# Down products in halves of 256 columns, raw weight slices fetched in two parts, and a low rank part moved by one slice

## The diff under test

It does three things. First, in tiles of four the down product of a (slice, output block) pair becomes two products of 256 columns, the second half of the columns ahead of the first; each half waits for its own half of the hidden values, for which a new semaphore `hid2_ok` is counted. Second, SyncE waits for the up and gate split, issues the transfers of up and gate, then waits for the down split and issues the down transfer. Third, in tiles of three and two the low rank product and the outputs of the tile before come one slice later, the last output after slice 7 and ahead of its down product.

```diff
-            def load_plain(e, j):
+            def load_plain(e, j, down_free=lambda: None):
                 ...
                 sp.dma_start(w_raw[:, j % 2, W_UP:W_PLAIN], we[e, j, :, UP:DOWN]).then_inc(landed, 16)
+                down_free()
                 sp.dma_start(w_raw[:, j % 2, W_DOWN:W_ROW], we[e, j, :, DOWN:BIAS]).then_inc(landed, 16)
...
             def raw_free(t, j):
-                sp.wait_ge(wa_ok, NJ * t + j + 2)
-                sp.wait_ge(wd_ok, NJ * t + j + 2)
+                split = sp.snap(NJ * t + j + 2)
+                sp.compute_val(split)
+                sp.wait_ge(wa_ok, split)
                 sp.wait_ge(table_ok, 1)
+                def down_free():
+                    sp.wait_ge(wd_ok, split)
+                    sp.wait_ge(table_ok, 1)
+                return down_free
...
-            def down_part(t, n, j, d):
-                if j == 0:
+            def down_part(t, j, d, half):
+                if j == 0 and half:
                     pe.wait_ge(y_f_ok, DC * (t - 1) + d + 1)
+                w, x = slice(d * P, (d + 1) * P), slice(half * HALF, (half + 1) * HALF)
+                ins = product(y_ps[d][:, x], d_hi[:, j % DRING, w], d_lo[:, j % DRING, w],
+                              hid_hi[:, j % 2, x], hid_lo[:, j % 2, x], j == 0 and half == 1, True, True)
...
                 def downs(chunks):
-                    for n in chunks:
-                        ...
-                        if d == 0:
-                            down_wait(d_t, at)
-                        down_part(d_t, G, at, d)
+                    for half in (1, 0):
+                        for n in chunks:
+                            ...
+                            if d == 0 and half:
+                                pe.wait_ge(wd_ok, NJ * d_t + at + 1)
+                                pe.wait_ge(hid2_ok, NJ * (d_t - 1) + at + 1)
+                            elif d == 0:
+                                pe.wait_ge(hid_ok, NJ * d_t + at + 1)
+                            down_part(d_t, at, d, half)
...
-                    if back is not None and j == 1:
+                    if back is not None and j == 2:
                         lora_a(back, n)
-                    if back is not None and 2 <= j < 2 + DC:
-                        outputs(back, n, j - 2, False)
+                    if back is not None and 3 <= j < 2 + DC:
+                        outputs(back, n, j - 3, False)
+                if back is not None:
+                    outputs(back, n, DC - 1, False)
                 down(t, n, NJ - 1, back)
```

More of the change, by code:

```diff
@@ L201, in build @@
         silu2_ok, hid2_f_ok, hid2_hi_ok = sem("silu2_ok"), sem("hid2_f_ok"), sem("hid2_hi_ok")
+        hid2_ok = sem("hid2_ok")
         y_f_ok, yt_ok = sem("y_f_ok"), sem("yt_ok")
@@ L361, in sums_of, with load_blocks @@
                 return count
-            def load_blocks(e, j, sums_count):
+            def load_blocks(e, j, sums_count, down_free):
                 landed = w_in[j % 2]
@@ L422, in lead @@
                     k = j + LOAD
-                    raw_free(0, j)
+                    down_free = raw_free(0, j)
                     if j == 2:
@@ L426, in lead @@
                     if k < NJ:
-                        load_plain(here, k)
+                        load_plain(here, k, down_free)
                     else:
-                        load_blocks(after, k % NJ, sums_after)
+                        load_blocks(after, k % NJ, sums_after, down_free)
                     if j == 5:
@@ L460, in whole @@
                         load_plain_layer(1, x_lo, w_lo)
-                    raw_free(t, j)
+                    down_free = raw_free(t, j)
                     if tail and m >= NJ:
-                        load_plain(after, m % NJ)
+                        load_plain(after, m % NJ, down_free)
                     else:
-                        load_blocks(here if m < NJ else after, m % NJ, sums_here if m < NJ else sums_after)
+                        load_blocks(here if m < NJ else after, m % NJ, sums_here if m < NJ else sums_after, down_free)
                     if j == 0 and not first:
@@ L496, in tile @@
                         load_x(t + 1, ahead)
-                    load_plain(here if k < NJ else after, k % NJ)
+                    load_plain(here if k < NJ else after, k % NJ, down_free)
                     if j == 1:
@@ L650, in down_wait, with down_whole @@
                 pe.wait_ge(wd_ok, NJ * t + j + 1)
-            def down_part(t, n, j, d):
-                if j == 0:
+            def down_part(t, j, d, half):
+                if j == 0 and half:
                     pe.wait_ge(y_f_ok, DC * (t - 1) + d + 1)
+                w, x = slice(d * P, (d + 1) * P), slice(half * HALF, (half + 1) * HALF)
+                ins = product(y_ps[d][:, x], d_hi[:, j % DRING, w], d_lo[:, j % DRING, w],
+                              hid_hi[:, j % 2, x], hid_lo[:, j % 2, x], j == 0 and half == 1, True, True)
+                if j == NJ - 1 and not half:
+                    ins.then_inc(down_ok, 1)
+            def down_whole(t, n, j, d):
                 w = slice(d * P, (d + 1) * P)
@@ L668, in down @@
                 for d in range(DC):
[L669 to L673, removed]
+                    down_whole(t, n, j, d)
             def lora_a(t, n):
@@ L724, in downs @@
                 def downs(chunks):
-                    for n in chunks:
-                        d_t, at, d = (t, n // DC, n % DC) if n >= 0 else (k, NJ - 1, n + DC)
-                        if d == 0:
-                            down_wait(d_t, at)
-                        down_part(d_t, G, at, d)
+                    for half in (1, 0):
+                        for n in chunks:
+                            d_t, at, d = (t, n // DC, n % DC) if n >= 0 else (k, NJ - 1, n + DC)
+                            if first and n < 0:
+                                if half and d == 0:
+                                    down_wait(d_t, at)
+                                if half:
+                                    down_whole(d_t, G, at, d)
+                                continue
+                            if d == 0 and half:
[4 more added lines that the diff above has]
+                            down_part(d_t, at, d, half)
                 for i, j in enumerate(SLICES):
@@ L1043, in tile @@
                         split_y(back, n, range(DC // 2, DC))
-                    if back is not None and j == 2:
+                    if back is not None and j == 3:
                         split_a(back, n)
-                    if back is not None and 3 <= j < 3 + DC:
-                        drain_output(back, n, j - 3, o_ps)
+                    if back is not None and 4 <= j < 3 + DC:
+                        drain_output(back, n, j - 4, o_ps)
                     if j == NJ - 1:
@@ L1055, in tile @@
                             split_x(t + 1, n, c)
+                if back is not None:
+                    drain_output(back, n, DC - 1, o_ps)
                 split_y(t, n, range(DC // 2))
@@ L1287, in split_hid_halves @@
                 dve.wait_ge(hid2_hi_ok, r + 1)
-                nc.vector.tensor_tensor(hid_lo[:, j % 2, HALF:N], gate[:, j % 2, HALF:N], hid_hi[:, j % 2, HALF:N],
-                                        ALU.subtract)
+                low(hid_lo[:, j % 2, HALF:N], gate[:, j % 2, HALF:N], hid_hi[:, j % 2, HALF:N], hid2_ok)
                 dve.wait_ge(hid_hi_ok, NJ * t + j + 1)
```

## What the kernel has to compute

```python
# first layer, weights of expert argmax(cond): H = 1024, D = 512
up = einsum('bsd,bhd->bsh', x, wu) + bu
gate = einsum('bsd,bhd->bsh', x, wg) + bg
hidden = silu(up) * gate
x = x + einsum('bsh,bdh->bsd', hidden, wd) + bd
# second layer: D -> D, and 8 adapters of rank 16
out = einsum('btc,oc->bto', x, W_base) + b_base
h = einsum('btc,erc->bter', x, As)
x = x + out + 2.0 * einsum('bter,eor,be->bto', h, Bs, cond)
```

## Baseline

| | before |
|---|---|
| median of 3 runs | 2593.29 us |
| the profiled execution, its own time | 2595.62 us |
| its span | 2593.8 us |
| TensorE (PE) busy | 2548.6 us, 98% |
| weight loads (PEld), over the matmuls | 2395.8 us, 92% |
| VectorE (DVE) busy | 1970.7 us, 76% |
| ScalarE (ACT) busy | 1536.9 us, 59% |
| matmuls | 17912 |
| matmuls into y_ps with 512 columns | 2592 |

### Its profile

The page is one execution under the profiler, slowest core; times in us unless marked ns, Lnnn a source line. Parts: engine busy times, 40 slices in busy tenths (PEclk is TensorE's granted clock), DMA queues, the critical chain, the costliest instruction groups (busy, mean ns, idle before and its releaser), DMA issues.

```text
span 2593.8 us, 56262 instructions
## 1 busy us (share of the span) xinstructions
PE 2548.6 (98%) x17912; PEld 2395.8 (92%) x17912; DVE 1970.7 (76%) x3235; ACT 1536.9 (59%) x2892; POOL 427.0 (16%) x580
## 2 busy tenths in 40 slices
PE   6999999999999999999999999999999999999998
PEld 5899999999999999999999999999999999999998
DVE  6888888888888888888888888877888874444555
ACT  3566666666666666666666666666666654443454
POOL 3432232222222322222222210000000000000000
PEclk9999999999999999999999999999999999999999
DMA  6866667666677667677667666556556564433454
GB/s 206 289 221 227 239 236 250 226 235 231 231 252 242 226 228 237 235 248 250 219 225 254 235 223 216 173 184 214 189 198 217 173 214 127 123 122 122 143 171 154
DMA packets 273516, 545.11 MB, mean 210 GB/s; under 512 B 69168, under 2 KB 74416, under 8 KB 273328
## 3 DMA queue, kind: packets, MB, share of 16 engines
q1 hardware_dynamic: 251520, 476.46, 54.8%
q0 software_dynamic: 21504, 67.13, 7.3%
q10 hardware_dynamic: 432, 0.80, 0.1%
HBM read 472.95 MB, written 71.30 MB: 210 GB/s over the span
## 4 chain that ended last, share of the span: by engine, by line
PE 90%; DVE 4%; issue 2%; ACT 2%; DMA 1%; SPq 0%; DVEq 0%; ACTq 0%
PE y_ps L608 9%; PE y_ps L610 9%; PE y_ps L609 9%; PE up_ps L608 7%; PE up_ps L610 7%; PE up_ps L609 7%; PE gate_ps L608 6%; PE gate_ps L609 6%; PE gate_ps L610 6%; PE pair_ps L608 6%; PE pair_ps L610 6%; PE pair_ps L609 6%; PE o_ps L608 2%; PE o_ps L610 2%; PE o_ps L609 2%
## 5 line engine op out<-in xcount | busy, mean ns | idle before, releaser
L1175 DVE TENSOR_TENSOR w_lo<-w_raw,w_hi 128x1792 fp32r<-128x1792 f32 (+1 forms) x281 | 515.0, 1833 | 148.3 <-ACT w_hi L849 145.0
L849 ACT ACTIVATE w_hi<-w_raw 128x1792 fp32r<-128x1792 f32 (+1 forms) x281 | 428.5, 1525 | 33.0 <-DMA w_bias<-we_dram 31.2
L608 PE MATMUL y_ps<-hid_hi,d_hi 128*128 128x512 f32 (+2 forms) x1120 | 422.8, 377 | 6.9 <-DVE hid_lo L1175 6.4
L610 PE MATMUL y_ps<-hid_hi,d_lo 128*128 128x512 f32 (+2 forms) x1120 | 420.8, 376 | 0.0
L609 PE MATMUL y_ps<-hid_lo,d_hi 128*128 128x512 f32 (+2 forms) x1120 | 420.3, 375 | 0.0
L608 PE MATMUL up_ps<-x_hi,w_hi 128*128 128x256 f32 (+2 forms) x1328 | 384.6, 290 | 12.4 <-DVE x_lo L1175 10.7
L610 PE MATMUL up_ps<-x_hi,w_lo 128*128 128x256 f32 (+2 forms) x1328 | 383.5, 289 | 0.0
L609 PE MATMUL up_ps<-x_lo,w_hi 128*128 128x256 f32 (+2 forms) x1328 | 383.3, 289 | 0.0
L608 PE MATMUL gate_ps<-x_hi,w_hi 128*128 128x256 f32 (+2 forms) x1120 | 324.8, 290 | 0.8 <-DVE gate L1432 0.8
L609 PE MATMUL gate_ps<-x_lo,w_hi 128*128 128x256 f32 (+2 forms) x1120 | 324.4, 290 | 0.0
L610 PE MATMUL gate_ps<-x_hi,w_lo 128*128 128x256 f32 (+2 forms) x1120 | 324.0, 289 | 0.0
(11 more groups left out here) (209 smaller groups left out, 6166.6 us busy)
## 6 DMA issues: line engine op xcount, KB each, us to landing
w_raw<-we_dram SPq DMA_DIRECT2D x433, 256.0 KB, 2.9
w_raw<-sums SPq DMA_DIRECT2D x208, 512.0 KB, 4.0
w_raw<-we_dram SPq DMA_DIRECT2D x208, 384.0 KB, 4.4
x_raw<-xt_dram SPq DMA_DIRECT2D x130, 256.5 KB
made<-we_dram POOLq DMA_DIRECT2D x64, 512.0 KB, 4.7
sums<-made POOLq DMA_DIRECT2D x256, 128.0 KB, 3.7
out<-late SPq DMA_DIRECT2D x128, 256.0 KB, 2.5
w_hi<-layer SPq DMA_DIRECT2D x105, 256.0 KB, 4.2
```

Source lines behind the costliest of these rows:

```text
L608: nc.tensor.matmul(ps, left_hi, right_hi, start=start, stop=False, skip_group_check=more)
L610: return nc.tensor.matmul(ps, left_lo, right_hi, start=False, stop=stop, skip_group_check=more)
L849: nc.scalar.activation(out, raw, ACT.Copy).then_inc(done, 1)
L1175: nc.vector.tensor_tensor(out, raw, hi, ALU.subtract).then_inc(done, 1)
```

## Expected

The prediction took TensorE to bound the kernel almost everywhere and summed 2593.3 - 3 - 6 - 2 + 1 = 2583 us. It predicted 2584 us, with a range of 2575 to 2597 us.

## Measured

About level: a run takes 0.25% less time than it did.

| | before | after |
|---|---|---|
| median of 10 runs | 2592.34 us | 2585.93 us |
| ratio, 95% interval | | 0.9975 (0.9966 to 0.9985) |
| the profiled execution, its own time | 2595.62 us | 2585.79 us |
| its span | 2593.8 us | 2583.9 us |
| matmuls | 17912 | 20408 |

What follows compares the result with a forecast made beforehand.

Steps and rivals of the forecast that it cites:

- A half matmul costs half: Down products in tiles of four: two 256-column halves, 0.117 us each start to start, cost what one whole did, 0.233 us.
- a microsecond or two: TensorE's stream with 4,992 half matmuls for 2,496 whole: as long within this rounding allowance; the sum adds 1 us.
- The wait for the hidden values in tiles of four: Down product's wait for the hidden values' low part, a small piece of 8.5 us idle: 3 us won over 26 tiles.
- The first tile of two: Weights set its pace; fetching up and gate ahead wins about 1.5 us on four pairs of slices, 6 us.
- The later low rank part: It fills the wait ahead of a small tile's last down product: about 2 us over six tiles, an estimate.
- The way to slower: In down products, doubled weight loads don't keep pace: 5 ns more a half, 25 us, less 11 us won: 2607 us.

## Review

### Why the prediction was right in direction and range and wrong in the size of two terms

The measured 2585.93 us lies 2 us from the predicted 2584 us (its sum came to 2583), on the side that was forecast. The gain is 6.4 us where the terms came to 10 us, and that the time is as close as this is in part luck: the first tile of two was priced about 3 us too high by the traces, the low rank part about 1 us too low, and the kernel before is 1 us faster in ten runs than in the three that the sum started from. Step by step:

- **A half matmul costs half.** The prediction set aside the longer records (0.28 us for 256 columns, 0.40 us for 512) and took the distance from start to start. This held: 2,496 more matmuls, and tiles of four take 78.13 us each against 78.26 us. By the Trainium skill, "TensorE: Matmul & The Clock Gate", section "Back-to-back issue gap", the distance of isolated matmuls at full clock is columns / 2.4 + 2.5 ns; an estimate from it is 109 and 216 ns. The trace has 117 and 232.5 ns and decides the size; the proportion, two halves against a whole, agrees to within 2 ns. The allowance of "a microsecond or two" was small: by the mean distances the halves cost 3.3 to 3.7 us.
- **The wait for the hidden values in tiles of four: 3 us predicted.** Halves alone gave a ratio of 0.9987, 3.4 us, with an interval from 1 to 5.7 us; but the changed kernel with whole down products in place of halves loses only 0.05%, within the intervals (0.9980 against 0.9975). The mechanism is shown: late starts of down products behind `hid_lo`, the low part of the hidden values, fall from 7.3 to 1.1 us with halves alone, and with halves that wait for both parts of the hidden values there is no gain at all, ratio 1.0006. What the traces show of the rest is the dearer pair of halves and a pause of TensorE that is 0.6 us longer at the end of the tiles of four, with a fall of the clock behind it in two of four profiles. The mean granted clock is 0.999 in 7 of 10 executions of the whole change and in 2 of 11 without halves, and where it falls there, the tile behind the pause takes 1.5 us more; that this is what eats up the halves' gain is likely and not shown. How much of the gain is left in the whole change, from nothing to 3 us, stays open.
- **The first tile of two: 6 us predicted.** This is the term that was mis-sized. The prediction found 10.0 us from one split of down weights to the next but one, about 1.5 us more than TensorE needs, and took it for all four pairs of slices. In the same tile two of the six such distances are over 10 us and the other four are 8.4 to 8.8 us; TensorE was idle for 5.4 us of the whole tile, less than the 6 us to be won. It also read 3.5 us of idle time as the next tile's, of which 3.0 us are this tile's own wait ahead of its last down product. With the fetch in two parts the tile takes 50.0 to 50.2 us, in all three profiles with it. The size came from one profile in which the tile took 54.05 us and pulled a stretch at half clock behind it; in four other profiles with the fetch in one part it took 51.7 to 52.7 us. The tile gains about 2 us, and with up to 0.7 us in the next the fetch is worth under 3 us by the traces. To this comes the clock: its mean is 0.999 in 28 of 53 executions of the kernel before, which then took 2 to 3 us longer, and in none of 8 with the fetch alone. The ratio of the fetch alone, 0.9979 (0.9969 to 0.9989), is too wide to say more.
- **The later low rank part: 2 us predicted.** It gave about 2.8 us: 0.75 us in each of three tiles of two and 0.6 us in the second tile of three, 0.11% by the times. The prediction had named the right wait, the last down product's, and underrated it, but not in all six tiles: in the third and fourth tiles of three the wait went and the tile stayed at 63.5 us, since its other matmuls start 1.1 ns farther apart, for a reason that stays open.
- **The way to slower**, weight loads that don't keep pace at 5 ns more a half, did not come: the distance grew by under 1 ns a half, with weight loads busy for 97% of the span.

The main cause of the measured 0.25% is the small tiles, less than a fifth of the time: the fetch and the later low rank part together, without halves, took the kernel from 2592.47 to 2586.20 us, ratio 0.9980 (0.9971 to 0.9989). The tiles of four, 75% of the time, had little to give, since by its records TensorE was already at work in all but 0.5% of it. The parts alone add up to 0.45%, more than the 0.25% of the whole, but each has an uncertainty of about 0.1%. By the tiles in the traces they add up to about 7 us, within the interval of the whole (3.9 to 8.8 us): 2.1 to 2.8 us for the fetch, 2.8 us for the low rank part, and for the halves an estimate of 1.7 us, from tiles of four that are 0.09 us shorter in the mean of three kernels with halves than in the mean of four with whole products, 25 times, less the 0.6 us of the pause.

### What to carry to other kernels

Read what a matmul costs from start to start and not from its record, and find hidden waits the same way: a 0.2 us delay showed no idle time. Before a wait in one trace is given a price, ask how much of it another execution would have; a tile that waits on transfers and then loses clock is a case of its own, and the same tile in five profiles without the fetch ranged over 2.3 us. Where a kernel is bound by one engine almost throughout, look for gains where its pipeline is drained: at the ends of tiles and in the small ones, where filling a gap with work that must be done anyway can be free. Then measure each tile: of six tiles whose wait was filled here, two became no shorter.

### What the runs showed of the hardware

Weight loads of 128 columns are recorded at 188 ns each, one for every matmul, and with 256-column matmuls starting every 0.117 us they overlap each other and the matmuls: 20,408 x 188 ns are 3837 us in a span of 2583.9 us, with no loss beyond 1 ns a matmul. The Trainium skill, "TensorE: Matmul & The Clock Gate", section "The mechanism", says that a weight load goes ahead of running matmuls where it targets other row groups or the background weight buffer, and, further down, that it overlaps them only where the row groups differ. The products here use all 128 rows, and the overlap runs through the whole trace. So the trace contradicts the narrower rule and fits the wider one by its weight buffer alone, which no run here shows by itself.

The granted clock fell to its lower level, 1.2 GHz, behind pauses of TensorE in the middle of the kernel, and only in some executions. It fell behind the one pause of 3.0 us, and behind the pause of 2.2 us in two of the four profiles that have it; behind a pause of 2.0 us in one profile and of 1.55 us in four it did not. At the end of the tiles of four it cost about 1.5 us each time, the difference between 72.6 and 71.1 us for the tile behind it.

Matmuls with 384 columns start 175.3 ns apart in the mean in a tile of three that has a wait of TensorE at its end, and 176.4 ns apart in the same tile without that wait, so that the tile is as long with the wait as without it. The runs do not show why.
